# Quartered weight DMAs between row fetches, and feature copies between poolings, in an embedding-bag network

**Profiler page.** How to read it: one execution, slowest core, us unless ns; L and a number is a source line. 1 busy time by engine, 2 the same in 40 slices (tenths; PEclk the granted TensorE clock), 3 DMA queues, 4 the chain that set the end, 5 groups by cost and what they waited for, 6 DMA issues and landing times.

```text
span 4145.0 us, 60722 instructions
## 1 busy us (share of the span) xinstructions
PE 1986.3 (48%) x9803; PEld 1695.0 (41%) x9803; DVE 810.9 (20%) x1356; ACT 33.4 (1%) x89; POOL 3020.2 (73%) x3206
## 2 busy tenths in 40 slices
PE   0000199302982049710697008950099401997729
PEld 0000087202861048610585007830088201886629
DVE  0010122201222113221122112220122211232301
ACT  0000000000000000000000000000000000000001
POOL 7777777777777777777777777777777777777740
PEclk9999999656996579855898558975599755998869
DMA  2222144331534324342343423434143431546535
GB/s 65 59 64 60 28 131 108 110 96 30 159 80 124 81 62 142 79 130 60 94 112 101 125 41 96 126 98 125 29 130 92 126 96 28 172 121 223 161 131 182
DMA packets 266992, 422.12 MB, mean 102 GB/s; under 512 B 94323, under 2 KB 124356, under 8 KB 266564
## 3 DMA queue, kind: packets, MB, share of 16 engines
q1 hardware_dynamic: 143456, 310.55, 23.0%
q0 software_dynamic: 102400, 105.06, 11.4%
q10 hardware_dynamic: 20708, 2.24, 2.3%
HBM read 417.57 MB, written 0.01 MB: 101 GB/s over the span
## 4 chain that ended last, share of the span: by engine, by line
POOL 45%; PE 19%; issue 17%; SPq 13%; DMA 4%; DVE 1%; POOLq 0%; ACT 0%; DVEq 0%
POOL rows L206 43%; PE sums L394 12%; SPq L525 10%; PE first_sum L364 7%; DMA rows<-in_emb_table,idx_b 2%; POOL shared L206 2%; SPq L174 2%; DMA weights<-in_w 1%; DVE pooled L260 1%; DMA rows<-in_emb_table,idx_a 0%; PE turned L347 0%; DMA shared<-in_emb_table,idx_b 0%; SPq L503 0%; DMA shared<-in_emb_table 0%; POOLq L229 0%
## 5 line engine op out<-in xcount | busy, mean ns | idle before, releaser
L206 POOL DMA_INDIRECT rows<-in_emb_table,idx_a x1792 | 1691.0, 944 | 549.2 <-issue 546.5
L206 POOL DMA_INDIRECT rows<-in_emb_table,idx_b x1280 | 1207.6, 943 | 390.6 <-issue 384.8
L364 PE MATMUL first_sum<-feat,weights 128*128 128x256 f32 (+1 forms) x1872 | 402.8, 373 | 1820.0 <-DVE feat L272 1756.5
L364 PEld LDWEIGHTS first_sum<-feat,weights 128*128 128x128 f32 x1872 | 336.8, 202 | 1863.5 <-issue 1818.9
L394 PE MATMUL sums<-hidden,weights 128*128 128x256 f32 (+1 forms) x4680 | 960.2, 366 | 159.2 <-DMA weights<-in_w 159.2
L394 PEld LDWEIGHTS sums<-hidden,weights 128*128 128x128 f32 x4680 | 824.8, 195 | 295.3 <-issue 198.9
L260 DVE TENSOR_REDUCE pooled<-rows 128x64 f32<-128x512 f32 x384 | 385.4, 1014 | 1519.9 <-DMA rows<-in_emb_table,idx_b 1240.3
L394 PE MATMUL sums<-feat,weights 128*128 128x256 f32 (+1 forms) x2808 | 563.1, 364 | 42.3 <-DMA weights<-in_w 42.3
L394 PEld LDWEIGHTS sums<-feat,weights 128*128 128x128 f32 x2808 | 497.8, 196 | 105.1 <-issue 45.0
L282 DVE SCALAR_TENSOR_TENSOR sums<-sums,vecs,feat 128x256 f32<-128x256 f32 (+1 forms) x351 | 162.6, 463 | 824.6 <-PE sums L394 817.6
L206 POOL DMA_INDIRECT shared<-in_emb_table,idx_b x128 | 120.8, 944 | 39.0 <-issue 39.0
(11 more groups left out here) (17 smaller groups left out, 20.4 us busy)
## 6 DMA issues: line engine op xcount, KB each, us to landing
shared<-in_emb_table SPq DMA_DIRECT2D x8192, 0.2 KB
shared<-in_emb_table ACTq DMA_DIRECT2D x8192, 0.2 KB
weights<-in_w SPq DMA_DIRECT2D x27, 3584.0 KB
weights<-in_w SPq DMA_DIRECT2D x27, 3072.0 KB
weights<-in_w SPq DMA_DIRECT2D x18, 3328.0 KB
weights<-in_w SPq DMA_DIRECT2D x18, 1664.0 KB
rows<-in_emb_table,idx_a POOLq DMA_INDIRECT x1792
rows<-in_emb_table,idx_b POOLq DMA_INDIRECT x1280
```

What stands on the lines that cost most here:

```text
L206: return pool.indirect_dma_start(out=to[:, at * DIM:(at + 1) * DIM], out_offset=None, in_=table, in_offset=bass.IndirectOffsetOnAxis(ap=id ...
L364: last = nc.tensor.matmul(first_sum[:, m, 0:N], block_of(j, k, m), feat[:, k, 0:N], start=(k == 0 and m % PER_BANK == 0), stop=(k == CHUNK ...
```

**Timings so far.**

| What | Value |
|---|---|
| Time, median of 3 runs | 4148.62 us (4146.34 to 4150.23) |
| The profiled execution | 4146.84 us, span 4145.0 us |
| Mean granted TensorE clock | 0.797 |
| TensorE matmul busy | 1986.3 us (48%) |
| VectorE busy | 810.9 us (20%) |
| GpSimd busy | 3020.2 us (73%) |
| Weights and lent rows, queue q1 | 310.55 MB, 23.0% of 16 engines' span |
| Gathers, queue q0 | 105.06 MB, 11.4% |

**Reference program.**

```python
pooled = emb_table[x].sum(axis=2)              # (B, 26, 8) indices, (125000, 64) table
feat = pooled.reshape(x.shape[0], -1)          # (B, 1664)
for w1, b1, w2, b2 in blocks:                  # hidden sizes 1024, 1024, 512
    h = jax.nn.relu(feat @ w1 + b1)
    feat = jax.nn.relu(h @ w2 + b2 + feat)
return jax.nn.sigmoid(feat @ lin_w + lin_b)
```

**Modification.** Each weight piece is loaded by four DMAs, each a range of its rows of 128, and the row fetches of a band are split by unit, so that in a wide pass a part comes after every 16 row DMAs (48 parts over the first 48 of 64 batches). The wait for a used piece stands before its first part. Every batch reads its indices into registers by itself: 16 at a time, where a wide band read 32 at once. The table of lent indices is laid out by pass and unit for this, and ScalarE loads it and fetches its own rows in the same batches. VectorE no longer copies the 13 turned chunks after all poolings of a pass: it copies chunk k-1 after the poolings of chunk k. The last pass, whose copies ScalarE makes, stays as it is.

```diff
-    LENT = (4, 4)
+    LENT = {2: ((4, 4), (4, 4)), 1: ((4, 4),)}
...
+    PARTS = 4
...
-        def rows_at(engine, f, p, units, q):
-
-            each = QUARTERS * LENT[f]
-            start = units_before(p, units) * each
+        def rows_at(engine, f, p, units, u, q):
+
+            start = band_start(p, units, f) + QUARTERS * sum(lent(units, v, f) for v in range(u))
             _, vals = nc.values_load_multi_w_load_instructions(
-                lent_at[f][q:q + 1, bass.ds(start, units * each)], engines=[engine],
+                lent_at[f][q:q + 1, bass.ds(start, QUARTERS * lent(units, u, f))], engines=[engine],
...
             def one_pass(p, units, early, after, after_units):
 
                 helped = after is None
-                pool_fields(p, units, early, units * FIELDS)
                 N = units * P
-                for k in range(0 if helped else CHUNKS):
-                    dve.wait_ge(chunks_turned, p * CHUNKS + (CHUNKS + k + 1))
-                    nc.vector.tensor_copy(feat[:, k, 0:N], turned[:, k % 2, 0:N]).then_inc(feat_copied, 1)
+
+                for k in range(CHUNKS + 1):
+                    pool_fields(p, units, max(early, k * units * FPC), min(k + 1, CHUNKS) * units * FPC)
+                    if k and not helped:
+                        dve.wait_ge(chunks_turned, p * CHUNKS + (CHUNKS + k))
+                        nc.vector.tensor_copy(feat[:, k - 1, 0:N],
+                                              turned[:, (k - 1) % 2, 0:N]).then_inc(feat_copied, 1)
...
-            def load_piece(j):
+            def load_part(j, part):
                 i, r0, r1, c0, c1 = PIECES[j]
-                to = weights[:, j % WSLOTS, 0:(r1 - r0) * (c1 - c0) * P]
-                sp.dma_start(to.rearrange("p (k c) -> p k c", k=r1 - r0),
-                             matrices[i].rearrange("(k p) c -> p k c", p=P)[:, r0:r1, c0 * P:c1 * P]
+                a, z = (r0 + (r1 - r0) * n // PARTS for n in (part, part + 1))
+                width = (c1 - c0) * P
+                to = weights[:, j % WSLOTS, (a - r0) * width:(z - r0) * width]
+                sp.dma_start(to.rearrange("p (k c) -> p k c", k=z - a),
+                             matrices[i].rearrange("(k p) c -> p k c", p=P)[:, a:z, c0 * P:c1 * P]
                              ).then_inc(weight_landed[j % WSLOTS], 16)
...
-            def next_piece(p, j, more):
-
-                if j + WSLOTS < PIECE_COUNT or more:
+            def next_part(p, j, part):
+
+                if part == 0:
                     piece_used(p, j)
-                    load_piece((j + WSLOTS) % PIECE_COUNT)
-
-            def fetch(p, units, q):
-                at = rows_at(SP_ENGINE, 0, p, units, q)
-                for n, (u, j, b) in enumerate(product(range(units), range(QUARTERS), range(LENT[0]))):
+                load_part((j + WSLOTS) % PIECE_COUNT, part)
+
+            def fetch(p, units, u, q):
+                at = rows_at(SP_ENGINE, 0, p, units, u, q)
+                for n, (j, b) in enumerate(product(range(QUARTERS), range(lent(units, u, 0)))):
                     sp.dma_start(lent_home(u, 0, j, q, b), row_of(at[n])).then_inc(sp_landed[u][j], 16)
...
+                parts = (WSLOTS if before is None else PIECE_COUNT) * PARTS
                 loaded = 0
-                for q in range(BANDS):
-                    fetch(p, units, q)
-                    while loaded < min(pieces, pieces * (q + 1) // bands):
+                batches = list(product(range(BANDS), range(units)))
+                for n, (q, u) in enumerate(batches):
+                    fetch(p, units, u, q)
+                    for loaded in range(loaded, min(parts, int(parts * (n + 1) / (over * len(batches))))):
                         if before is None:
-                            load_piece(loaded)
+                            load_part(loaded // PARTS, loaded % PARTS)
                         else:
-                            next_piece(before, loaded, True)
+                            next_part(before, loaded // PARTS, loaded % PARTS)
                         loaded += 1
```

More of the change, by code:

```diff
@@ L47, in build_rec, with lent, band_start @@
     assert OWN % SLOTS == 0 and ROW_BYTES == 1 << ROW_SHIFT
+    def lent(p_units, u, f):
+        return LENT[p_units][u][f]
+    ALL_PASSES = [(p * WIDE, WIDE) for p in range(WIDE_PASSES)] + [
+        (WIDE_PASSES * WIDE + p, 1) for p in range(NARROW_PASSES)]
+    BAND_OF_PASS = {(units, f): QUARTERS * sum(lent(units, u, f) for u in range(units))
+                    for units in (WIDE, 1) for f in range(FPC)}
+    def band_start(p, units, f):
+        wide, narrow = BAND_OF_PASS[WIDE, f], BAND_OF_PASS[1, f]
+        return p * wide if units == WIDE else p * narrow + WIDE_PASSES * (wide - narrow)
+    BAND_ALL = [band_start(PASSES, 1, f) for f in range(FPC)]
     matrices = [w for pair in zip(w1s, w2s) for w in pair]
@@ L110, in build_rec @@
         idx_b = sb("idx_b", [P, WIDE, (CHUNKS - IDX_HALF) * FPC * BAG], r_x.dtype)
-        lent_idx = [sb(f"lent_idx_{f}", [BANDS, UNITS * QUARTERS * LENT[f]], r_x.dtype) for f in range(FPC)]
-        lent_at = [sb(f"lent_at_{f}", [BANDS, UNITS * QUARTERS * LENT[f]], r_x.dtype) for f in range(FPC)]
+        lent_idx = [sb(f"lent_idx_{f}", [BANDS, BAND_ALL[f]], r_x.dtype) for f in range(FPC)]
+        lent_at = [sb(f"lent_at_{f}", [BANDS, BAND_ALL[f]], r_x.dtype) for f in range(FPC)]
         rows = sb("rows", [P, SLOTS, BAG * DIM])
@@ L185, in row_of, with lent_source, lent_place @@
             return table_bytes[bass.ds(at, ROW_BYTES)].rearrange("(a c) -> a c", a=1)
[L187 to L193, removed]
+        def lent_source(p, u, f):
+            first, units = ALL_PASSES[p]
+            n = first + u
+            return r_x[n * P:(n + 1) * P, FIELDS - FPC + f, 0:lent(units, u, f)].rearrange(
+                "(j q) b -> q j b", q=BANDS)
+        def lent_place(p, u, f):
+            _, units = ALL_PASSES[p]
+            each = lent(units, u, f)
+            start = band_start(p, units, f) + QUARTERS * sum(lent(units, v, f) for v in range(u))
+            return lent_idx[f][:, start:start + QUARTERS * each].rearrange("q (j b) -> q j b", b=each)
+        LENT_LOADS = [sum(units * FPC for _, units in some) for some in (ALL_PASSES[:1], ALL_PASSES[1:])]
         block = ctx.enter_context(nc.Block())
@@ L221, in gather @@
                         pool.sem_inc(fields_begun, 1)
-                        for b in range(LENT[f], BAG):
+                        for b in range(lent(units, u, f), BAG):
                             column(shared[:, u, f, :], b, idx, u, col + b).then_inc(pool_landed[u][f], 16)
@@ L241, in _, with landed_by @@
             dve.sem_inc(fields_pooled, BASE)
+            def landed_by(p, units, of, u, f):
+                wide, narrow = of(lent(WIDE, u, f)), of(lent(1, 0, f))
+                if units == WIDE:
+                    return (p + 1) * wide
+                return (p + 1) * narrow + WIDE_PASSES * (wide - narrow)
             def pool_fields(p, units, start, end):
@@ L249, in pool_fields @@
                     if g == LAST:
[L250 to L254, removed]
+                        dve.wait_ge(pool_landed[u][f], landed_by(p, units, lambda n: BAG - n, u, f) * 16)
+                        for j in range(QUARTERS):
+                            dve.wait_ge((sp_landed, act_landed)[f][u][j],
+                                        landed_by(p, units, lambda n: n, u, f) * (BANDS * 16))
                         source = shared[:, u, f, :]
@@ L305, in one_pass, with place_rows @@
                     nc.vector.tensor_copy(logits[:, 0:N], first_sum[0:1, 0, 0:N]).then_inc(logits_copied, 1)
-            def place_rows(u0, u1):
+            def place_rows(p0, p1):
                 for f in range(FPC):
-                    each = QUARTERS * LENT[f]
+                    start = band_start(p0, ALL_PASSES[p0][1], f)
+                    end = BAND_ALL[f] if p1 == PASSES else band_start(p1, ALL_PASSES[p1][1], f)
                     nc.vector.tensor_single_scalar(
-                        lent_at[f][:, u0 * each:u1 * each], lent_idx[f][:, u0 * each:u1 * each],
+                        lent_at[f][:, start:end], lent_idx[f][:, start:end],
                         ROW_SHIFT, op=ALU.logical_shift_left).then_inc(lent_at_ready, 1)
[L315 to L318, removed]
+            dve.wait_ge(first_lent_loaded, LENT_LOADS[0] * 16)
+            place_rows(0, 1)
+            dve.wait_ge(other_lent_loaded, LENT_LOADS[1] * 16)
+            place_rows(1, PASSES)
             dve.wait_ge(vecs_turned, 1)
@@ L341, in piece_landed @@
             def piece_landed(p, j):
-                pe.wait_ge(weight_landed[j % WSLOTS], p * (PIECE_COUNT // WSLOTS * 16) + (j // WSLOTS + 1) * 16)
+                pe.wait_ge(weight_landed[j % WSLOTS],
+                           p * (PIECE_COUNT // WSLOTS * PARTS * 16) + (j // WSLOTS + 1) * PARTS * 16)
             def turn(p, units, k):
@@ L425, in _ @@
         def _(act):
```

(36 more changed lines are left out.)

**Effect.** The edit saved 0.53% of the run time.

| | before | after |
|---|---|---|
| Time, median of five runs each | 4148.62 us (4146.34 to 4150.23) | 4126.56 us (4124.86 to 4128.04) |
| Ratio to before, 95% interval | | 0.9947 [0.9932, 0.9961] |
| Span of the profiled execution | 4145.0 us | 4123.0 us |
| Mean granted TensorE clock | 0.797 | 0.779 |

A forecast was written before the change was run, and what follows sets the result against it. SyncE's lent rows in the two narrow passes were taken to hold up the end; then GpSimd's last gather at 3999, pooled 4004, plus a 109 us tail gives span 4113 to 4118. Forecast 4119 us, range 4109 to 4152.

The forecast's parts named there:

- What bounds the end: Two narrow passes: VectorE waits for SyncE's lent rows until 4036, GpSimd's last gather is at 3999; up to about 33 us.
- the end of the waits: Narrow passes: the earlier first matrix mostly ends SyncE's waits for used pieces; counted within the 20 to 35 us.
- Quarters remove most stalls, a narrow pass takes about 240 us, and GpSimd sets the end: Narrow stage: about 240 us instead of 264, less than GpSimd's 250, so GpSimd sets the end.
- the stalls and waits of a narrow pass: SyncE, narrow pass: row issues stalling behind whole pieces, with waits for used pieces, 20 to 35 us.
- the issues that it adds: SyncE: 36 more weight issues a pass at 0.4 to 0.5 us each, 16 us.
- That GpSimd is the next bound behind SyncE: End of the kernel: GpSimd's last gather at 3999, landed and pooled 4004, then a tail of 109 us.
- the predicted 4113 to 4118: Span of the execution in us, with GpSimd's last gather setting the end and a tail of 109 us.
- The rival for the wide passes: Stalls follow bytes, not DMA size: 38 us more against 17 slack, SyncE binds, about 4270 us; slower overall 0.17.
- the 86 that the prediction counted: SyncE, wide pass before the change: about 86 us of row stalls behind whole pieces over 24 bands.
- the 22 us that were foreseen: SyncE, wide passes: 32 more index reads a pass, estimated at 22 us.

The follow-up runs named there:

- halves: The changed kernel with each weight piece loaded by two DMAs instead of four: 4123.83 us, ratio 0.9943 to the kernel before.

**Why the prediction was right, and where it was not.**

**What bounds the end: right.** The prediction said that not GpSimd's gathers but SyncE's lent rows in the two narrow passes hold up the end, by about 33 us. All of the gain was found there: the first narrow pass went from 269.0 to 254.1 us, the last from 263.4 to 256.1, the tail stayed at 108.7 us and the wide passes at GpSimd's pace. The measured time, 4126.56 us, is 22 us below the 4148.62 before. The forecast, 4119, had 29.6 us; its range, up to 4152, held the time of before too and so says little by itself.

**The main cause.** Two things kept SyncE from issuing in a narrow pass: waits for weight slots that TensorE had not finished with, and row issues that stall in a queue that holds weights. Each part of the change removes one, and either alone falls short. With the copies between the poolings alone, the 26.6 us of waits in the first narrow pass went, but 17 us of them came back as longer row issues behind whole pieces, and the kernel took 4136.1 us, 11.6 less than before. With the quarters alone it took 4158.9 us, 11.2 more than before, since the first quarter of a piece is asked for earlier than a whole piece was and the waits grew to 41.6 us. Together they bring 22 us. So the copies are what makes the change pay: put into the kernel with quarters they take off 4158.9 - 4126.6 = 32 us, while quarters put into the kernel with the copies take off 4136.1 - 4126.6 = 9.5 us. (Quarters here stands for all of the change but the copies; the fetches split by unit alter only the wide passes.) The prediction had named both, the end of the waits in half a sentence, and had not seen that quarters alone would lose.

**"Quarters remove most stalls, a narrow pass takes about 240 us, and GpSimd sets the end": this step failed in the last pass.** It took 256.1 us and SyncE's rows still came last: VectorE stood idle for 18.5 us before its last two poolings. The sum itself was short: the prediction put the stalls and waits of a narrow pass, which the change was to end, at 20 to 35 us and the issues that it adds at 16, but 240 is 264 less 24 with no issues added. Its own terms give 264 - 35 + 16 = 245 to 264 - 20 + 16 = 260, and 256.1 lies there. The other term that was mis-sized is the rest of the stall. A free band, the reading of 16 indices and the fetch of their rows with little queued ahead, takes 6.5 us: 51.98 us for the last eight in a run that loaded only half the columns of each weight DMA in the last pass. So 24 bands take 156. What is left of the 24 bands that have weights between them is issue time and stall:

| last narrow pass, 24 bands with weights | us | issuing weights | stall left | last 8 bands |
|---|---|---|---|---|
| whole pieces, with the copies | 205.4 | 12 x 0.41 = 5 | 44 | 56.4 |
| halves, with the copies | 199.0 | 24 x 0.41 = 10 | 33 | 53.4 |
| quarters (the change) | 203.0 | 48 x 0.47 = 23 | 24 | 53.0 |
| quarters of half the bytes | 187.2 | 48 x 0.47 = 23 | 9 | 52.0 |

Quarters take away 20 us of stall and put in 18 us of issues; another 3 us come from the last eight bands, behind the last piece. Halves did as well, at 4123.8 us. Halving the bytes took away 15 of the 24 us that were left, with the same 48 issues, so the number of DMAs is not what holds the rows up. That run halved the bytes queued, the size of each DMA and the length of each run of bytes at once. Since smaller DMAs alone, at equal bytes, took 11 us away (whole to halves) and 9 more (halves to quarters), a part of the 15 may be size; which of the three acts was not told apart.

**That GpSimd is the next bound behind SyncE: not in the last pass.** With half the bytes all fields were pooled by 4003.6 us, at GpSimd's pace, and TensorE still turned the last chunk only at 4010.3. ScalarE copies the first chunks of that pass only after its own rows are fetched and the result of the pass before is stored, at 3985.9; from there TensorE works without a pause. In the changed kernel this chain stood idle for 4.5 us before SyncE's last rows were pooled. So of the 18.5 us that VectorE still stood idle only a part could be had: with half the bytes the span fell by 8.5. The prediction's sum left this chain out. It cost little here: from the start of the last pooling to the end took 4114.5 - 4002.6 = 111.9 us, where it took 4123.0 - 4015.2 = 107.8 in the changed kernel, so the span still lies in the predicted 4113 to 4118.

**The rival for the wide passes: it did not come.** The strongest rival said that stalls follow the bytes and not the size of a DMA, so that the added issues and index reads, 38 us, would make SyncE bind each wide pass, at 4270 us. In the wide pass near 2504 to 3004 us a batch of 16 rows with one part behind it takes 6.9 us at best, 48 of them 331, and they took 352 us (2509 to 2861): some 21 us of stall are left. Before, the same 24 bands took 369 us (2509.39 to 2878.69); less 24 free bands of 12.4 us and 12 issues of 0.41, that leaves about 66 us of stall, not the 86 that the prediction counted. So stall fell at equal bytes, and SyncE ended 42 us ahead of GpSimd. Spreading the 48 parts over 352 us leaves about as much stall (21 us) as over 203 us in the last pass (24). The index reads cost less than the 22 us that were foreseen: the gap from the end of a weight issue to the next row was 2.27 us before for a band of 32 rows and is 1.39 us now for each of its two batches, which makes about 16 us for 32 bands.

**That the stall sits in SyncE's own queue** is shown by ScalarE, which fetches as many rows in the same time through a queue without weights. In the two narrow passes of the kernel before (duration of an issue in ns, least/median/most):

```profile
L442 ACTq DMA_DIRECT2D shared<-in_emb_table x1024: 222/222/521, 3504.2 to 3987.7; - x171
L525 SPq DMA_DIRECT2D shared<-in_emb_table x1024: 227/228/5348, 3504.5 to 4035.0; - x171
```

The medians are close, and only SyncE's longest is 5.3 us. After the change it was 3.1 us, with half the bytes 1.6; ScalarE's stayed at 0.7 us or less. The Trainium skill, page "DMA: Bandwidth & Descriptors", section "Queues, rings and completion order", says that SyncE and ScalarE own a queue row each and that on each DMA engine the descriptors of a ring are consumed in order. This trace agrees as far as it reaches, since it shows the issue of a row and not how its descriptors are consumed: rows stall in the queue that also holds the weights (up to 5348 ns) and not in the other (up to 521 ns).

**What to carry to other kernels.**

When small, urgent DMAs share an issuing engine with bulk loads, look at that engine's own timeline: waits for buffers to come free and issues that stall behind the bulk hide each other, so removing one alone gives back part of it. Splitting the bulk pays only as far as the saved stall exceeds the added issues, and a split load asks for its buffer sooner, so make sure first that the buffer is free sooner. Price the whole lane of that engine against the next bound, and follow the chain behind it to the end: against GpSimd's last gather some 33 us seemed to be free and 22 came, and of VectorE's last wait of 18.5 us only 4.5 were also a wait of TensorE.

**What the runs showed of the hardware that was not expected.**

- Waits hid stalls: taking 26.6 us of waits out of SyncE's lane in the first narrow pass shortened that pass by only 9.3 us while pieces were whole.
- A small store can take long to be done: ScalarE's store of the 128 results of a pass (out<-prob, 0.5 KB) held up its next copy for 9.7 us before the change, 9.8 after and 10.3 with half the bytes.
- With the copies spread between the poolings TensorE's first matrix runs in short bursts between idle times (near 3484 us 16 matmuls and then 15 us of idle), and its matmuls are slower on average: 373 ns before, 426 ns after, at a mean granted clock of 0.779 of full speed (2.4 GHz) instead of 0.797, so with more of its time at the lower level of 1.2 GHz. The copies bring this, not the quarters: the copies alone gave 0.777, the quarters alone 0.797. It costs nothing in a wide pass, as TensorE is not the bound there and the pass still ends with GpSimd. The group before and after (line, engine, operation, count | busy us, mean ns | idle before):

```profile
L364 PE MATMUL first_sum<-feat,weights 128*128 128x256 f32 (+1 forms) x1872 | 402.8, 373 | 1820.0 <-DVE feat L272 1756.5
L402 PE MATMUL first_sum<-feat,weights 128*128 128x256 f32 (+1 forms) x1872 | 487.7, 426 | 374.5 <-DVE feat L307 226.6
```
